# New instruction orders on TensorE, ScalarE, VectorE and GpSimd in a graph-attention and mixture-of-experts layer

**Trace summary.** How to read it: one execution, slowest core, us unless ns; L and a number is a source line. 1 busy time by engine, 2 the same in 40 slices (tenths; PEclk the granted TensorE clock), 3 DMA queues, 4 the chain that set the end, 5 groups by cost and what they waited for, 6 DMA issues and landing times.

```text
span 148.1 us, 1680 instructions; the slowest of 8 cores (146.7 to 148.1 us)
## 1 busy us (share of the span) xinstructions
PE 140.0 (95%) x514; PEld 69.0 (47%) x514; DVE 88.6 (60%) x282; ACT 55.2 (37%) x124; POOL 29.7 (20%) x37
## 2 busy tenths in 40 slices
PE   6999897699999999999999999999999999999991
PEld 1543552486664455453455454544444444444440
DVE  5749899979979958974244338926503224521441
ACT  3103024243494856064162735561332450235200
POOL 5269395302202023220003006200003000000000
PEclk9999999689999999999999999999999999999999
DMA  4899000000000000000010000000010000100001
GB/s 143 173 320 299 39 0 0 4 0 0 0 0 0 4 4 0 0 0 0 0 69 2 4 0 0 0 0 0 19 52 2 0 0 0 71 4 0 0 0 71
DMA packets 1896, 4.75 MB, mean 32 GB/s; under 512 B 216, under 2 KB 352, under 8 KB 1888
## 3 DMA queue, kind: packets, MB, share of 16 engines
q1 hardware_dynamic: 1888, 4.65, 10.3%
HBM read 3.60 MB, written 1.05 MB: 31 GB/s over the span
## 4 chain that ended last, share of the span: by engine, by line
PE 74%; DVE 11%; DMA 7%; issue 3%; SPq 3%
PE Z L423 19%; PE Y L442 19%; PE Z L433 19%; DMA tok_in<-in_tok_dram 7%; PE Z L406 2%; PE F L344 2%; DVE xw L557 2%; PE F L355 1%; PE F L360 1%; DVE factor L560 1%; DVE pt L592 1%; PE F L367 1%; DVE stat_a L531 1%; PE F L391 1%; PE F L384 1%
## 5 line engine op out<-in xcount | busy, mean ns | idle before, releaser
L708 DVE SCALAR_TENSOR_TENSOR h<-Z,neg_t,route 128x512 f32<-128x512 f32 x32 | 23.8, 750 | 40.4 <-PE Z L433 36.1
L521 ACT ACTIVATE h<-Z,t_col,s_col 128x512 f32<-128x512 f32 x32 | 24.9, 777 | 36.9 <-PE Z L423 35.8
L423 PE MATMUL Z<-xt,e 128*128 128x512 f32 x64 | 32.3, 604 | 0.0
L433 PE MATMUL Z<-h,e 128*128 128x512 f32 x64 | 31.4, 595 | 0.0
L442 PE MATMUL Y<-h,eo 128*128 128x512 f32 x64 | 31.3, 599 | 0.0
L320 PE MATMUL Z<-steady 128*128 128x512 bf16 x73 | 18.8, 409 | 1.5 <-DVE steady L690 1.5
L433 PEld LDWEIGHTS Z<-h,e 128*128 128x128 f32 x64 | 11.8, 190 | 13.5 <-issue 12.7
L442 PEld LDWEIGHTS Y<-h,eo 128*128 128x128 f32 x64 | 11.7, 190 | 12.6 <-issue 12.0
L423 PEld LDWEIGHTS Z<-xt,e 128*128 128x128 f32 x64 | 11.2, 190 | 9.9 <-issue 9.1
L320 PEld LDWEIGHTS Z<-steady 128*128 128x128 bf16 x73 | 7.5, 104 | 10.1 <-issue 2.4
L756 POOL TENSOR_TENSOR residual<-residual,y_bias 128x512 f32<-128x512 f32 x4 | 5.1, 1268 | 29.6 <-ACT y_bias L509 16.8
(11 more groups left out here) (139 smaller groups left out, 153.0 us busy)
## 6 DMA issues: line engine op xcount, KB each, us to landing
tok_in<-in_tok_dram SPq DMA_DIRECT2D x4, 384.0 KB, 8.5
out_dram<-out_sb SPq DMA_DIRECT2D x4, 256.0 KB, 2.0
e2t<-in_e2t_dram SPq DMA_DIRECT2D x1, 512.0 KB, 8.0
eo<-in_eo_dram SPq DMA_DIRECT2D x1, 512.0 KB, 9.1
e<-in_e_dram SPq DMA_DIRECT2D x1, 512.0 KB, 10.2
packed<-in_pack_dram SPq DMA_DIRECT2D x1, 305.0 KB, 6.0
packed<-in_pack_dram SPq DMA_DIRECT2D x1, 128.5 KB, 2.2
rows_sb<-in_rows_dram SPq DMA_DIRECT2D x1, 8.0 KB
```

The lines of the kernel that those rows point to most:

```text
L423: pe.matmul(Z1[:, i % 2, :], e1[:, e, :], xt[g % 2][:, :], start=True, stop=True).then_inc(s.z1_done, 1)
L433: pe.matmul(Z2[:, i % 2, :], e2[:, e, :], h1[d][:, :], start=True, stop=True).then_inc(s.z2_done, 1)
L521: act.activation(h1[d][:, :], Z1[:, i % 2, :], ACT.Relu, bias=t_col[:, 0, e:e + 1], scale=s_col[:, 0, e:e + 1]).then_inc(s.h1_ready, 1)
L708: dve.scalar_tensor_tensor(by_batch(h2[d]), Z2[:, i % 2, :].rearrange("p (b q) -> p b q", q=C), neg_t2[:, e:e + 1], route[g % 2][:, e, :]. ...
```

**Starting point.**

| what | value |
|---|---|
| time, median of 3 (lowest to highest) | 150.06 us (150.0 to 150.36) |
| the profiled execution: its time, the span of its slowest core | 149.94 us, 148.1 us |
| spans of the 8 cores | 146.7 to 148.1 us |
| mean granted TensorE clock of the 8 cores | 0.985 to 1.0 |
| TensorE busy | 140.0 us (95%) |
| VectorE busy | 88.6 us (60%) |
| ScalarE busy | 55.2 us (37%) |
| GpSimd busy | 29.7 us (20%) |
| shares of the chain that ended last | PE 74%, DVE 11%, DMA 7% |

**Computes.**

```python
def reference(x, adj, ...):
    h = _layernorm(x)
    Wh = h @ W                                      # (8, 2048, 128), in blocks of k = 64 tokens
    e = leaky(Whc @ a, 0.2)
    scores = softmax(blocks * e[..., :, None])      # the 64 x 64 diagonal blocks of adj
    out = einsum('bcij,bcjf->bcif', scores, Whc)
    y = leaky(leaky(out @ W1 + b1) @ W2 + b2) @ W3 + b3
    x = x + _layernorm(y + out) * ln_g + ln_b
    f = _layernorm(x)
    w = softmax(mean(f, axis=0) @ Wr + br)          # one weight per position and expert
    h1 = relu(_bn(einsum('bfd,edh->bfeh', f, W1) + b1))      # 8 experts, all of them used
    h2 = relu(_bn(einsum('bfeh,ehk->bfek', h1, W2) + b2))
    return x + einsum('bfed,fe->bfd', einsum('bfeh,ehd->bfed', h2, Wo) + bo, w)
```

**Patch.** Nothing but the four order lists changes: the same stages run with the same operands, buffers and semaphores. The 73 `warm` products become 57. In the list of VectorE, group 0 goes ahead of what belongs to the other groups in several places (`weigh.0` ahead of `stats_a.1`; `leaky1.0` ahead of `xw.2` and `fsum.2`; `leaky2.0` ahead of `weigh.2`), and `xw.3`, `fsum.3`, `stats_a.3`, `weigh.3` and `probs.3` move back, most of them behind the first `h2`. On TensorE `c_row` and `e2_turn` are spread between the products of group 0, `mlp1.0` goes ahead of `zmix.0`, and `turn.3` to `x1_turn.3` and `y_bias.3` come later among the expert products. On GpSimd `bn_rstd` and `e2_cols.0` go ahead of `rstd_a.1`.

```diff
--- before.py
+++ after.py
@@ -776,36 +776,36 @@
 
 
 PE_ORDER = order("""
-    warm.5 wprep warm.40 turn.0 warm.6 mix.0 warm.4 zmix.0 mlp1.0 warm.10 mlp2.0 c_row.0 c_row.1 c_row.2 c_row.3
-    turn.1 zmlp.0 e2_turn.0 mix.1 e2_turn.1 warm.2 zmix.1 mlp1.1 turn.2 x1_turn.0 warm.6 mix.2 mlp2.1 mlp1.2
-    x_turn.0 zmix.2 zmlp.1 L1.0 router.0 L1.1 L1.2 L2.0 L1.3 L1.4 mlp2.2 rw_turn.0 L1.5 L1.6 route.0 L2.1 zmlp.2
-    y_bias.0 L2.2 x_turn.1 L3.0 L3.1 L3.2 router.1 turn.3 L2.3 L2.4 L1.7 mix.3 L1.8 L2.5 L2.6 L3.3 L3.4 L3.5
-    rw_turn.1 L3.6 L2.7 L2.8 route.1 mlp1.3 L3.7 y_bias.1 L1.9 x1_turn.1 x1_turn.2 L3.8 L2.9 x_turn.2 zmix.3 L1.10
-    router.2 L1.11 mlp2.3 L2.10 rw_turn.2 L3.9 L1.12 route.2 zmlp.3 L1.13 y_bias.2 L1.14 L2.11 L1.15 L2.12 L2.13
-    L1.16 x1_turn.3 L1.17 L3.10 L3.11 L2.14 L2.15 x_turn.3 L2.16 L2.17 L3.12 router.3 L3.13 L3.14 L3.15 L1.18
-    rw_turn.3 L1.19 L3.16 route.3 L3.17 L2.18 L2.19 y_bias.3 L1.20 L3.18 L3.19 L2.20 L1.21 L1.22 L3.20 L1.23 L1.24
-    L2.21 L1.25 L2.22 L3.21 L2.23 L3.22 L2.24 L3.23 L2.25 L1.26 L3.24 L3.25 L2.26 L1.27 L1.28 L3.26 L1.29 L1.30
-    L2.27 L2.28 L1.31 L3.27 L2.29 L3.28 L2.30 L2.31 L3.29 L3.30 L3.31
+    warm.6 wprep warm.39 turn.0 warm.5 mix.0 c_row.0 e2_turn.0 mlp1.0 zmix.0 warm.2 mlp2.0 c_row.1 warm.1 e2_turn.1
+    c_row.2 turn.1 zmlp.0 warm.2 mix.1 c_row.3 warm.2 mlp1.1 turn.2 zmix.1 x1_turn.0 mix.2 mlp2.1 mlp1.2 zmix.2
+    x_turn.0 zmlp.1 L1.0 router.0 L1.1 mlp2.2 L1.2 L1.3 rw_turn.0 L2.0 L2.1 route.0 L1.4 L1.5 zmlp.2 L2.2 L1.6 L2.3
+    L2.4 L1.7 L3.0 x_turn.1 L3.1 L3.2 L3.3 router.1 L1.8 y_bias.0 L2.5 L1.9 L2.6 L2.7 L3.4 L3.5 L3.6 rw_turn.1 L1.10
+    L3.7 L1.11 route.1 L1.12 L2.8 L1.13 L2.9 L2.10 turn.3 L1.14 y_bias.1 L2.11 L2.12 L3.8 mix.3 L2.13 x1_turn.1
+    L1.15 L2.14 x_turn.2 x1_turn.2 L3.9 L1.16 L3.10 mlp1.3 router.2 L3.11 L1.17 L3.12 L2.15 L1.18 L3.13 mlp2.3 L1.19
+    rw_turn.2 zmix.3 zmlp.3 route.2 L2.16 L1.20 L3.14 L3.15 L1.21 L2.17 L1.22 y_bias.2 L2.18 L2.19 L3.16 x_turn.3
+    L3.17 L3.18 L2.20 L2.21 L1.23 L2.22 L3.19 router.3 L1.24 L1.25 L2.23 L3.20 L2.24 L3.21 L1.26 rw_turn.3 L3.22
+    L2.25 route.3 L1.27 L1.28 L3.23 L2.26 L2.27 L3.24 L1.29 L1.30 L3.25 L2.28 L1.31 x1_turn.3 L2.29 L3.26 L3.27
+    L2.30 L2.31 L3.28 L3.29 y_bias.3 L3.30 L3.31
 """)
 ACT_ORDER = order("""
-    w_copy exp.0 mix.0 lin1.0 exp.1 lin2.0 exp.2 e2.0 mix.1 e2.1 lin1.1 x1t.0 mix.2 lin2.1 exp.3 xt.0 lin1.2 h1.0
-    h1.1 h1.2 ex.0 h1.3 h1.4 lin2.2 rw_t.0 route.0 x1n.1 h1.5 h1.6 xt.1 y_bias.0 h1.7 mix.3 h1.8 x1n.2 ex.1 rw_t.1
-    route.1 lin1.3 y_bias.1 h1.9 x1t.1 x1t.2 xt.2 h1.10 ex.2 h1.11 lin2.3 rw_t.2 h1.12 route.2 h1.13 y_bias.2 h1.14
-    h1.15 h1.16 x1t.3 h1.17 x1n.3 xt.3 ex.3 h1.18 rw_t.3 h1.19 route.3 y_bias.3 h1.20 h1.21 h1.22 h1.23 h1.24 h1.25
-    h1.26 h1.27 h1.28 h1.29 h1.30 h1.31
+    w_copy exp.0 mix.0 e2.0 lin1.0 exp.1 lin2.0 e2.1 exp.2 mix.1 lin1.1 mix.2 x1t.0 lin2.1 lin1.2 xt.0 h1.0 h1.1
+    ex.0 lin2.2 h1.2 h1.3 rw_t.0 route.0 h1.4 h1.5 x1n.1 xt.1 h1.6 h1.7 h1.8 y_bias.0 h1.9 exp.3 ex.1 rw_t.1 h1.10
+    h1.11 route.1 h1.12 h1.13 x1n.2 y_bias.1 h1.14 x1t.1 mix.3 h1.15 xt.2 lin1.3 ex.2 h1.16 x1t.2 h1.17 h1.18 lin2.3
+    rw_t.2 route.2 h1.19 h1.20 x1n.3 h1.21 y_bias.2 xt.3 h1.22 h1.23 h1.24 h1.25 ex.3 h1.26 rw_t.3 route.3 h1.27
+    h1.28 h1.29 h1.30 h1.31 x1t.3 y_bias.3
 """)
 DVE_ORDER = order("""
-    consts w_centre stats_a.0 xw.0 fsum.0 stats_a.1 bn weigh.0 b3 probs.0 stats_a.2 pt.0 stats_a.3 xw.1 fsum.1 xw.2
-    xw.3 fsum.2 weigh.1 leaky1.0 bn2 probs.1 weigh.2 leaky2.0 c_row fsum.3 pt.1 stats_z.0 gain.0 probs.2 x1.0
-    stats_c.0 pt.2 leaky1.1 x1n.0 weigh.3 leaky2.1 probs.3 feat.0 stats_z.1 gain.1 leaky1.2 logit.0 x1.1 rw.0
-    stats_c.1 leaky2.2 shift.1 h2.0 h2.1 stats_z.2 h2.2 feat.1 gain.2 x1.2 pt.3 stats_c.2 h2.3 h2.4 shift.2 logit.1
-    h2.5 h2.6 rw.1 h2.7 h2.8 leaky1.3 out.0 h2.9 feat.2 logit.2 rw.2 h2.10 leaky2.3 stats_z.3 gain.3 h2.11 x1.3
-    stats_c.3 h2.12 h2.13 shift.3 h2.14 h2.15 feat.3 h2.16 logit.3 h2.17 rw.3 out.1 h2.18 h2.19 h2.20 h2.21 h2.22
-    h2.23 h2.24 out.2 h2.25 h2.26 h2.27 h2.28 h2.29 h2.30 h2.31 out.3
+    consts w_centre stats_a.0 xw.0 fsum.0 bn weigh.0 xw.1 fsum.1 stats_a.1 probs.0 bn2 pt.0 b3 stats_a.2 weigh.1
+    leaky1.0 xw.2 fsum.2 probs.1 leaky2.0 weigh.2 pt.1 stats_z.0 probs.2 gain.0 x1.0 pt.2 leaky1.1 stats_c.0 x1n.0
+    leaky2.1 xw.3 c_row feat.0 leaky1.2 stats_z.1 logit.0 rw.0 gain.1 x1.1 leaky2.2 stats_c.1 h2.0 h2.1 fsum.3
+    shift.1 h2.2 stats_a.3 h2.3 stats_z.2 weigh.3 feat.1 h2.4 gain.2 logit.1 h2.5 h2.6 h2.7 rw.1 x1.2 out.0 probs.3
+    stats_c.2 h2.8 h2.9 h2.10 pt.3 h2.11 shift.2 h2.12 feat.2 h2.13 h2.14 logit.2 leaky1.3 h2.15 rw.2 leaky2.3
+    stats_z.3 gain.3 x1.3 stats_c.3 h2.16 h2.17 shift.3 out.1 h2.18 h2.19 h2.20 feat.3 h2.21 h2.22 h2.23 logit.3
+    rw.3 h2.24 h2.25 out.2 h2.26 h2.27 h2.28 h2.29 h2.30 h2.31 out.3
 """)
 POOL_ORDER = order("""
-    consts rstd_a.0 xb.0 xb.1 rstd_a.1 bn_rstd rstd_a.2 rstd_a.3 xb.2 xb.3 e2_cols.0 e2_cols.1 rstd_b.0 rstd_c.0
-    rstd_b.1 rstd_c.1 rstd_b.2 residual.0 rstd_c.2 residual.1 rstd_b.3 residual.2 rstd_c.3 residual.3
+    consts rstd_a.0 bn_rstd e2_cols.0 rstd_a.1 rstd_a.2 e2_cols.1 xb.0 rstd_b.0 rstd_c.0 rstd_b.1 xb.1 rstd_c.1
+    rstd_a.3 rstd_b.2 xb.2 residual.0 rstd_c.2 xb.3 residual.1 rstd_b.3 rstd_c.3 residual.2 residual.3
 """)
 
 
```

**Forecast.** TensorE bounds the kernel from the first expert product on; ahead of it group 0's chain sets the time. Gains of 1.0, 1.8 and 2.4 us, less 0.4 and 0.3, sum to 4.5: 145.6 us, 8 in 10 within 142.8 to 149.0.

**Outcome.** Faster: a run takes 4.0% less time than it did.

The changed kernel takes 144.14 us (median of 4 runs, 143.67 to 144.43) against 150.07 us: ratio 0.960, 95% interval 0.957 to 0.963, or 5.9 us less. The forecast was 145.6 us. The profiled execution took 144.13 us; the spans of its cores are 140.6 to 142.2 us, and the mean granted TensorE clock is 1.0 on seven cores and 0.997 on one (0.996 to 1.0 in all four runs).

What follows compares the result with a forecast made beforehand.

Steps and rivals of the forecast that it cites:

- where the gain lies: Ahead of the first `L1`: it starts 4.8 us earlier, near 40.1 us; TensorE's expert products behind it stay, 82.6 us.
- 0.3 us for new stalls: Behind the first `L1`: group 3's scores on VectorE and the later last `y_bias` cost 0.3 us in new stalls.
- the terms of 1.8 and 2.4 us: VectorE, group 0: `leaky1.0` and `leaky2.0` start 1.8 and 2.4 us after their inputs, behind other groups' work; both counted as gained.
- the moved group 3 counted as a cost alone: Behind the first `L1`, VectorE gets group 3's scores as well: part of 0.3 us against the change for new stalls.
- the term of 1.0 us for the wait ahead of `weigh.0`: VectorE waits 1.89 us for group 1's tokens before `weigh.0`; the new list uses that wait, counted as 1.0 us gained.
- the two queueing terms: VectorE, group 0: waits of `leaky1.0` (1.8 us) and `leaky2.0` (2.4 us) behind other groups' work, both counted as gained.
- the term of 0.4 us against the change for TensorE's order: TensorE's head: `c_row` and `e2_turn` now stand between group 0's products, giving back an estimated 0.4 us.
- The rival, a falling clock with fewer idle products: TensorE's clock falls in the head, late `h2` stalls expert products: 5 us or more, ends at 151 us; slower, chance 0.10.

**Why the prediction was right in its sum and wrong in its largest terms.**

**The cause of the 5.9 us.** In the kernel before, VectorE's backlog set the start of the first expert product. The new lists take work out from ahead of that point and let TensorE run other products before VectorE gets there, so the first expert product starts about six microseconds earlier; the rest of the kernel takes 0.33 us longer. On a core with full clock in both kernels, VectorE reaches `x1n.0` (its last stage on the way to the first `L1`) 3.97 us earlier, as its busy time up to there fell from 30.68 to 26.98 us. 2.92 us of these 3.70 are group 3's `stats_a`, `xw` and `fsum`, by the run that put those three back ahead of `x1n.0` and changed nothing else; it took 147.03 us instead of 144.14. Most of the other 0.8 us is no moved work: one small operation of VectorE, which in the kernel before ran beside GpSimd's scaling of `e2t`, took 0.17 us instead of 0.96 (rows in the last section). With group 3's scores moved back alone, in the old head, the kernel took 147.49 us instead of 150.30. The other 2.24 us come from TensorE: it has run `mix.2` and `mlp1.2` before `x1n.0` starts and runs `zmix.2` beside it, so that only `x_turn.0` and `zmlp.1` are left, and the first `L1` follows 2.77 us behind `x1n.0` instead of 5.01. That shorter stretch alone is worth 0.7 us net, by the run that undid its two swaps (144.82 us), as VectorE waits 1.2 us for GpSimd in exchange. The prediction had no term for it.

**Right: where the gain lies, and that it is kept.** The prediction said that TensorE bounds the kernel from the first `L1` on, that its work there stays the same, and that the start of the first `L1` is what counts. It allowed 0.3 us for new stalls behind it; the measured figure is 0.33, though VectorE does 4.62 us more in that part. VectorE has room there, and TensorE waits only 0.42 us, once, for `rw.0`.

**Wrong: the terms of 1.8 and 2.4 us.** The prediction took the time that `leaky1.0` and `leaky2.0` waited behind other groups' work as a gain, to be had in full. With both put back behind `xw.2`, `fsum.2`, `weigh.1` and `weigh.2` the kernel took 146.78 us, 2.6 us more and not 4.2, and cores that kept their clock lost only 1.7 us up to `x1n.0`. Apart from `xw.3`, what stood ahead of the two stages (`xw.2`, `fsum.2`, `bn2`, `probs.1`, `weigh.1` and `weigh.2`) has to run ahead of `x1n.0` in either order, so a swap within the head doesn't shorten VectorE's list. It gains what idle time it closes. The step that failed is the reading of a queueing delay as the delay of the end: the prediction had the chain of group 0 set the time, and it was the amount of VectorE's work. The trace of before shows it. On the six cores that kept their clock, no wait of VectorE for another engine stands between `stats_a.2` and `x1n.0`, and that stretch took 23.48 to 23.55 us on each of them.

**Too small, and in part given back: the term of 1.0 us for the wait ahead of `weigh.0`.** On the core with full clock in both kernels, VectorE's waits for the tokens of groups 1 and 2 (1.77 and 0.94 us) are gone. Its wait for its first tokens grew from 0.35 to 1.80 us, as these landed later in that run, and the changed kernel has a new wait of 1.2 us for `rstd_c.0`. So all idle time fell by just 0.27 us.

**Wrong: the moved group 3 counted as a cost alone.** The prediction put group 3's scores down as stalls to come behind the first `L1`. It didn't count what their place in the head had cost. With the three stages put back the kernel took 2.9 us more; moved alone, in the old head, they gave 2.8 us of time, 2.0 of it by the median start of `x1n.0`. These 2 to 3 us stand against the 2.5 us by which the two queueing terms were too large at full clock (4.2 against 1.7), which is why the sum came out near: 4.5 us forecast, 5.9 measured. That two wrong terms nearly cancel is luck.

**Too narrow: the term of 0.4 us against the change for TensorE's order.** The prediction counted only that `c_row` and `e2_turn` now stand between group 0's products, without a row for the figure. As a delay of `mlp1.0` it is about right: on core 4 its input is there at 18.34 us and it starts at 18.66, 0.3 us later, behind those two. But it left out what the rest of TensorE's new order gains. With TensorE's and ScalarE's heads put back as before the kernel took 146.99 us, 2.9 us more than 144.14. There `mlp1.0` stands behind `zmix.0` and idle products, so VectorE waits 1.0 to 1.2 us for it; on six of the eight cores it also waits 0.6 to 2.2 us for `turn.0`, which is mainly that the idle products ahead of `turn.0` ran slower, for a reason that isn't shown. The parts add up to more than 5.9 us when each is undone by itself: the runs overlap (the old TensorE head holds one of the two swaps ahead of the first `L1` too), and a wait on one engine can hide another.

**The rival, a falling clock with fewer idle products.** It didn't happen: the granted clock of the changed kernel is 0.996 to 1.0 in all four runs. Without the 12 idle products behind `turn.0` the kernel took 144.35 us, which isn't told apart from 144.14; but in one of those four runs one core fell to 0.988 and the time was 145.52 us. In the kernel before, the cores with clocks of 0.985 and 0.988 started the first `L1` at 44.40 and 44.77 us, the other six at 43.41 to 44.19; so a fuller clock by itself accounts for some 0.6 us of the slowest core there. On the core with full clock in both kernels the last addition still starts 5.88 us earlier.

The Trainium skill, page "PSUM — Partial Sum Buffer", section "Engine vs sequencer instructions", says that the queues of ScalarE, VectorE and GpSimd are strictly first in, first out. The trace agrees: in the kernel before, `leaky1.0`, whose input had been there for 1.76 us, stood behind other groups' stages.

**What to carry to other kernels.**

Ahead of the point where another engine takes over as the limit, add up what the in-order engine must do before that point, and its idle time. Work moved behind the point, into a part where the engine has room, was gained nearly one for one here (2.92 us of work, 3.08 us of start); a swap of two stages that both stay ahead of it was worth little more than the idle time that it closed (1.7 us of start, 1.1 of them idle time), however long one of them had waited (4.2 us together). Then look at what the next engine still has to run once that point is reached, and let it run that while it waits.

**What the runs showed of the hardware.**

A gap of 2.4 us in TensorE's work was followed by a lower granted clock on some cores of a run and not on others, in the same program (the run with `leaky1.0` and `leaky2.0` put back): 0.60 on average in the four microseconds from 24 us on one core, where `mlp2.0` took 1.91 us, and 1.00 on another, where it took 1.12. Two of the eight cores lost their clock, and the slowest core, which sets the time, was one of them. The Trainium skill, page "TensorE: Matmul & The Clock Gate", Part 1, names 1.2 and 2.4 GHz as the clock's two levels. The durations of the four products of `c_row` right behind `mlp2.0`, 1.02 and 0.60 us, differ by a factor of 1.7, less than the 2 between these levels.

VectorE was held by GpSimd. In the changed kernel, core 4, one small addition took 0.97 us:

```profile
14.32 0.17 DVE L660 TENSOR_TENSOR t_col<-t_col,s_col 128x16 f32<-128x16 f32 x1
14.53 0.97 DVE L662 TENSOR_TENSOR t_col<-t_col,packed 128x16 f32<-128x16 f32 x1
```

```profile
14.43 1.04 POOL L766 TENSOR_TENSOR e2t<-e2t,s_col 128x512 f32<-128x512 f32 x1 [2.23 <-DVE s_col L657]
```

The operation ahead of it, of the same size, took 0.17 us; the addition ended at 15.50 us, just after GpSimd's scaling of `e2t` ended at 15.47. The Trainium skill, page "SBUF — State Buffer", section "SBUF: two separate sides", says that VectorE and GpSimd share a pair of ports as an exclusive lock, which a VectorE operation with two inputs in SBUF needs against a GpSimd operation that reads SBUF, and that the loser blocks for the whole instruction. The row agrees: an operation of 0.17 us took 0.8 us longer.

In the kernel before, core 4, GpSimd scales `e2t` twice in a row, and the operation behind that addition (`neg_t`) is held too; it ends at 27.65 us, just after GpSimd's second scaling at 27.62. In the changed kernel, where the second scaling comes later, it takes 0.17 us.

```profile
25.58 2.04 POOL L766 TENSOR_TENSOR e2t<-e2t,s_col 128x512 f32<-128x512 f32 x2 [1.83 <-DVE s_col L657]
26.69 0.96 DVE L664 TENSOR_SCALAR neg_t<-t_col 128x8 f32<-128x8 f32 x1
```
